# Down weights quantised in the first FFN tiles, keys projected a tile ahead, scaling on GpSimd, first loads reordered

## The chip, the cores and the metric

The kernel runs on the 8 cores of one Trainium2 chip, each core with its own part of the tokens and no exchange between cores. The metric is the time in device microseconds of the slowest core. A core has TensorE (PE) for matrix products, VectorE (DVE), ScalarE (ACT) and GpSimd (POOL) for elementwise work, SyncE (SP), which issues the transfers here, and 16 DMA engines between the main memory and the on-chip memory SBUF. PE writes to a second on-chip memory, PSUM.

## The reference

A transformer block on hidden states of 4 sequences of 4096 tokens with 1024 features, in float32:

```
n = layernorm(x)
q = softmax((n @ Wq.T + bq) @ Wfq.T + bfq)        # over all 1024 features
k = softmax((n @ Wk.T + bk) @ Wfk.T + bfk)
v = n @ Wv.T + bv
scores = q_h @ k_h.T  per head (16 heads of 64)
probs = scores / sum(scores)                        # linear attention
x = x + probs @ v
m = layernorm(x)
wq(w) = clip(round(w / mean|w|), -1, 1) * mean|w|   # three-valued weights
aq(x) = clip(round(x * 127 / max|x|), -128, 127) * max|x| / 127   # per token
y = x + aq(silu(aq(m) @ wq(Wgate).T) * (aq(m) @ wq(Wup).T)) @ wq(Wdown).T
```

Gate and up are 1024 to 4096, down is 4096 to 1024. Since attention is linear, only the sums of k·v and of k over all tokens are needed, for each head a 64 x 64 block and a column.

## The kernel before, in words

Each sequence is shared by two cores. A core takes 2048 tokens as its own (`x_own`, 16 tiles of 128) and reads the other half (`x_oth`) as well, since the sums need all 4096 tokens. It computes K and V for 32 tiles and Q, the FFN and the output for its own 16.

*Start.* Wk and Wfk are multiplied once to one matrix `wck` (in PSUM, copied out as `CKe`); a bias item `BK` is added to `bkc`. The weights come in 1024-column chunks through eight `stage` buffers and are cast to bf16 by DVE (even chunks) and ACT (odd ones).

*Slots.* A loop over 32 slots follows. Slot i holds, on PE, "items" of 16 matmuls of 512 columns into one of two PSUM banks of 1024 columns (`AB`): K of tile i, V of tile i, and in the own half (slots 16 to 31) Q of tile i - 16, in slots 4 to 12 one ninth of the combination of Wq and Wfq (`CQ`); besides these 8 transposes of the next normalised tile (`XT`), 8 of exp(Q) (`QT`) and 8 small products `KV` that add to the sums. DVE evicts K with its bias (L694), takes the maximum (L696), ACT takes the exponential (`ek`, L980), DVE the reciprocal of its sum (L711), and with that ACT evicts V (`vst`, L989). Q of the last three tiles (`DEFER`) comes after the slots.

*Weight units.* The FFN weights are 48 units of 128 x 2048 f32 (1 MB), 16 each for gate, up and down. Each unit is loaded twice: pass 1 takes the sum of absolute values on ACT (L280); once a matrix's mean is known (a matmul with ones, L302), pass 2 scales and rounds the unit on DVE (L271) and writes its sign as fp8 on ACT (L292). Units go through three buffers `wst`; a unit's load waits until the unit three before is done. Slots 3 to 15 carry 33 units, slots 16 to 31 carry 56, and the first two FFN tiles the last 7, which are down weights.

*FFN.* For each of 16 tiles: 8 pairs of gate and up products (`G`, `U`, L540) through two banks each, silu on ACT (L1042), the product with up on DVE (L932), the maximum, quantised values `hq` on ACT (L1059), 32 transposes (L505) through the one bank `T` to `hqT` (L1051), and the down product, 2 x 32 matmuls (L520), which stands one tile behind: after the gate and up products of tile t come the two halves of down of tile t - 1 with the transposes of the next input (`AT`) between.

Every engine runs its own list, written out in program order; a step waits for named events of other engines. What is queued behind a waiting step waits too. SP issues all loads and stores in one list.

## Time and profile before

| | us |
|---|---|
| median of 3 runs | 1246.35 (1242.31 to 1247.21) |
| the profiled execution's own time | 1242.09 |
| its span, slowest core (6) | 1240.6 |
| spans of all cores | 1236.2 to 1240.6 |
| PE busy in the span | 1113.9 |
| first matmul of the start | 16.37 |
| first K item | 60.89 |
| begin of slot 16 (K of tile 16) | 225.9 |
| last KV product | 467.8 |
| first gate product | 495.2 |
| third FFN tile begins | 597.4 |
| last FFN tile begins | 1171.3 |

The span runs from the first to the last instruction of one execution on the slowest core; the execution's own time is 1.5 us more. Rows of the timeline merge equal instructions that follow one another; the bracket at the end is the idle time before the first and what ended it. A busy PE is an engine with a matmul under way; matmuls are pipelined, so the mean of one is longer than the spacing. PEclk is the granted share of TensorE's clock.

### The profile page before, as it was taken

To read this page: it belongs to the slowest core of one execution; us is meant where nothing else is said; L and a number is where in the kernel's file an instruction comes from. 1 tells how busy PE (TensorE), PEld (TensorE's weight loads), DVE (VectorE), ACT (ScalarE), POOL (GpSimd) and SP (SyncE) were. 2 spreads that over 40 slices of the span, in tenths; PEclk is the share of its full clock that TensorE was granted. 3 is DMA by queue.
4 is the path that set the end of the run, shared out by engine and by line. 5 is a ranking of instruction groups with operands and counts; after the bars stand their busy time and mean duration, and the time that the engine had idled before them with its cause. 6 is when DMAs were issued, how large, how long until landed. Compare 5 with 4: busy or idle time off the path is not lost.

```text
span 1240.6 us, 14588 instructions; the slowest of 8 cores (1236.2 to 1240.6 us)
## 1 busy us (share of the span) xinstructions
PE 1113.9 (90%) x6014; PEld 540.2 (44%) x6054; DVE 677.7 (55%) x1214; ACT 558.9 (45%) x652; POOL 0.2 (0%) x4
## 2 busy tenths in 40 slices
...
GB/s 274 334 305 308 277 290 261 315 313 238 292 307 290 277 295 204 96 91 1 43 43 1 43 43 1 43 43 27 16 43 43 1 43 43 11 33 17 18 1 34
DMA packets 38578, 166.17 MB, mean 134 GB/s; under 512 B 4336, under 2 KB 4336, under 8 KB 30320
## 3 DMA queue, kind: packets, MB, share of 16 engines
...
## 4 chain that ended last, share of the span: by engine, by line
PE 66%; DVE 13%; DMA 11%; ACT 8%; issue 2%; SPq 1%; DVEq 0%; ACTq 0%
PE ps L540 33%; PE ps L520 18%; PE ps L366 9%; DMA wst<-wdT 5%; DVE wst L271 3%; DMA wst<-wgT 2%; PE ps L505 2%; DMA stage<-wfkT 2%; ACT wst L280 2%; DVE lg L694 2%; DVE nm L696 2%; DMA wst<-wuT 1%; ACT wdB L292 1%; PE ps L397 1%; DVE xh L675 1%
## 5 line engine op out<-in xcount | busy, mean ns | idle before, releaser
L540 PE MATMUL ps<-wg,aqT 128*128 128x512 fp8e4 x1024 | 245.0, 382 | 19.2 <-ACT silu L1042 15.4
L540 PE MATMUL ps<-wu,aqT 128*128 128x512 fp8e4 x1024 | 243.7, 381 | 2.7 <-DVE hmid L932 2.7
L1042 ACT ACTIVATE silu<-ps,l 128x512 f32<-128x512 f32 x128 | 87.6, 686 | 264.4 <-PE ps L540 226.9
L932 DVE SCALAR_TENSOR_TENSOR hmid<-ps,l,silu 128x512 f32<-128x512 f32 x128 | 95.8, 749 | 188.7 <-PE ps L540 160.4
L540 PEld LDWEIGHTS ps<-wu,aqT 128*128 128x128 bf16 x1024 | 100.6, 98 | 125.2 <-DVE hmid L932 3.5
L540 PEld LDWEIGHTS ps<-wg,aqT 128*128 128x128 bf16 x1024 | 97.7, 98 | 128.3 <-ACT silu L1042 17.8
L366 PE MATMUL ps<-wck,xT 128*128 128x512 bf16 x487 | 118.6, 394 | 18.7 <-ACT vst L989 16.7
L520 PE MATMUL ps<-wdA,hqT 128*128 128x512 fp8e4 x576 | 132.1, 384 | 0.0
L366 PE MATMUL ps<-wv,xT 128*128 128x512 bf16 x506 | 120.0, 390 | 6.5 <-ACT vst L989 5.8
L924 DVE SCALAR_TENSOR_TENSOR xr<-ps,hsc,xr 128x512 f32<-128x512 f32 x32 | 24.0, 751 | 173.3 <-PE ps L520 173.3
L1051 ACT ACTIVATE hqT<-ps 128x1024 bf16<-128x1024 f16 x64 | 65.5, 1024 | 92.9 <-PE ps L505 92.9
L520 PE MATMUL ps<-wdB,hqT 128*128 128x512 fp8e4 x448 | 101.9, 379 | 0.0
L280 ACT ACTIVATE wst<-wst 128x2048 f32<-128x2048 f32 x48 | 91.2, 1899 | 10.7 <-DMA wst<-wdT 10.5
L1059 ACT ACTIVATE hq<-hmid,hsc 128x1024 f16<-128x1024 f32 x64 | 68.3, 1136 | 60.6 <-DVE hsc L951 60.6
L520 PEld LDWEIGHTS ps<-wdA,hqT 128*128 128x128 bf16 x576 | 56.6, 99 | 66.6 <-issue 3.8
L271 DVE TENSOR_SCALAR wst<-wst,msum 128x2048 f32<-128x2048 f32 x48 | 61.2, 1281 | 43.9 <-DMA wst<-wgT 25.3
L366 PEld LDWEIGHTS ps<-wck,xT 128*128 128x128 bf16 x512 | 50.2, 101 | 75.6 <-ACT vst L989 17.8
L366 PEld LDWEIGHTS ps<-wv,xT 128*128 128x128 bf16 x512 | 50.4, 100 | 68.1 <-ACT vst L989 8.4
L938 DVE TENSOR_REDUCE hmx<-hmid 128x1 f32<-128x1024 f32 x64 | 78.1, 1220 | 2.2
L520 PEld LDWEIGHTS ps<-wdB,hqT 128*128 128x128 bf16 x448 | 43.9, 98 | 52.8
L366 PE MATMUL ps<-wcq,xT 128*128 128x512 bf16 x250 | 58.6, 385 | 3.2 <-DVE lg L694 2.8
L696 DVE TENSOR_REDUCE nm<-lg 128x1 f32<-128x1024 f32 x48 | 58.5, 1220 | 1.6
...
## 6 DMA issues: line engine op xcount, KB each, us to landing
...
stage<-wk SPq DMA_DIRECT2D x8, 512.0 KB, 12.4
...
```

The source lines that it names most:

```text
L271: dv(lambda e: e.tensor_scalar(b, b, msum[:, 4 + w:5 + w], ROUND32, op0=ALU.mult, op1=ALU.add), [at("wld", n), at("scale", w)], ("usc", n))
L280: ac(lambda e: e.activation(b, b, ACTF.Abs, bias=0.0, scale=1.0, accum_out=absc[:, k:k + 1]), [at("wld", n)], ("unit", n))
L366: pe(lambda e, h=h, c=c, l_=l_, r_=r_: e.matmul(AB[b][:, 512 * h:512 * h + 512], l_, r_, start=(c == 0), stop=(c == CH - 1)), (list(after) ...
L505: pe(lambda e, c=c, cc=cc: e.transpose(Th[:, c * 128:(c + 1) * 128], hq16[:, cc * 128:cc * 128 + 128], identh[...]), [at("hq", t, g), t_fr ...
L520: pe(lambda e, c=c: e.matmul(KB[1 + h], hqT[:, c * 128:c * 128 + 128], wd_rhs(c, h), start=(c == 0), stop=(c == 31)), [at("hqT", t, c // 8 ...
L540: pe(lambda e, c=c: e.matmul(out, a[:, c * 128:c * 128 + 128], w8[:, c * DI + 512 * oc:c * DI + 512 * oc + 512], start=(c == 0), stop=(c = ...
L696: dv(lambda e: e.reduce_max(nm[:, col:col + 1], o, axis=AX, negate=True), [at(*done)], done_max)
L932: dv(lambda e: e.scalar_tensor_tensor(hmid[:, 512 * oc:512 * oc + 512], U[oc % 2], l2[:, s + 6:s + 7], sl, op0=ALU.mult, op1=ALU.mult), [a ...
L938: dv(lambda e: e.tensor_reduce(hmx[:, s2 + k:s2 + k + 1], hmid[:, D * k:D * k + D], axis=AX, op=ALU.max, apply_absolute_value=True), [at(" ...
L1042: ac(lambda e: e.activation(silu[:, (oc % 2) * 512:(oc % 2) * 512 + 512], G[oc % 2], ACTF.Silu, bias=0.0, scale=l2[:, s + 5:s + 6]), [at(" ...
L1051: ac(lambda e: e.activation(hqT[:, g * D:(g + 1) * D], Th, ACTF.Copy, bias=-ROUND16, scale=1.0), [at("HT", t, g), at("down", t - 1, 1) if ...
L1059: ac(lambda e: e.activation(hq16[:, g * D:(g + 1) * D], hmid[:, g * D:(g + 1) * D], ACTF.Copy, bias=ROUND16, scale=hsc[:, s + 2:s + 3]), [ ...
```

## The change

- *Units.* Down weights leave the slots, except pass 1 of 8 units: slots 3 to 15 now carry the 32 pass-1 units of gate and up, slots 16 to 31 the 32 pass-2 units of gate and up and these 8 (3 units in slots 16 to 23, 2 after). FFN tile 0 carries the other 8 pass-1 units of down, tiles 1 to 3 carry 5, 5 and 6 pass-2 units; the mean of the down weights is taken at the start of tile 1. `wst` has four buffers in the slots, three in the FFN.
- *Scaling on Pool.* L271's operation moves from DVE's list to POOL's (`unit_gp`).
- *Down three tiles behind* (`LAG`). Down of tile t - 3 follows gate and up of tile t; `hqT` has three copies, and the x tiles six buffers. Down of tiles 13 to 15 comes at the end, after the last gate and up.
- *K a tile ahead.* K of tiles 0 and 1 comes before the slots; slot i has V of i, Q, CQ, K of i + 1, KV of i. Five Q items (`DEFER`) come late.
- *First loads.* Only the first 512 columns of `wfkT` are loaded with `wk`; the combination runs for these, then for the other half, j-major over eight banks. The biases come after the weights; bkc's addition waits for `biases`, the event of bv, which is the last of these loads.
- *bv.* It is added to x by Pool (`gp_xb`) instead of to `kvs` on DVE; the sums are copied by DVE (bank 0) and ACT (banks 1, 2).
- *Smaller.* The inverse root of tile 0 is taken by ACT; the down scale is taken when y is.

The list of DVE at the start, before, from the first transposed tile (xT) to the second; stage tiles are weight chunks, dS their events:

```order
L682 COPY xT<-ps 128x1024 [waits cPE]
L675 TENSOR_SCALAR xh<-xr,mv,rr 128x1024 [waits cAC]
L230 CAST wv<-stage 128x1024 [waits dS4]
L230 CAST wv<-stage 128x1024 [waits dS6]
L762 TENSOR_TENSOR bkc<-bkc,ps 128x1024
L682 COPY xT<-ps 128x1024 [waits cPE]
```

And after; the addition to bkc (L823) waits for dC1, the biases:

```order
L735 COPY xT<-ps 128x1024 [waits cPE]
L728 TENSOR_SCALAR xh<-xr,mv,rr 128x1024 [waits cAC]
L823 TENSOR_TENSOR bkc<-bkc,ps 128x1024 [waits dC1]
L265 CAST wv<-stage 128x1024 [waits dS0]
L747 TENSOR_TENSOR lg<-ps,bkc 128x1024 [waits cPE,cDV]
L751 TENSOR_REDUCE nm<-lg 128x1 [waits cDV]
L735 COPY xT<-ps 128x1024 [waits cPE]
L265 CAST wv<-stage 128x1024 [waits dS2]
```

In the new list the first K's eviction, the second xT and all casts of wv stand behind that wait; before, the casts of wv stood in front of the addition, which waited for no load.

The list of PE in a slot of the own half, before (wck is K, wv V, wcq Q):

```order
L366 MATMUL ps<-wck,xT 128x512 x16
L423 MATMUL ps<-identb,eq 128x128 x8
L366 MATMUL ps<-wv,xT 128x512 x16
L434 MATMUL ps<-vst,ek 128x129 x8
L366 MATMUL ps<-wcq,xT 128x512 x16
L414 MATMUL ps<-identb,xh 128x128 x8
L366 MATMUL ps<-wck,xT 128x512 x16
```

And after:

```order
L401 MATMUL ps<-wv,xT 128x512 x16
L448 MATMUL ps<-identb,eq 128x128 x8
L401 MATMUL ps<-wcq,xT 128x512 x16
L401 MATMUL ps<-wck,xT 128x512 x16
L459 MATMUL ps<-vst,ek 128x129 x8
L439 MATMUL ps<-identb,xh 128x128 x8
```

K now is the last of the three items and belongs to the next tile; V comes first.

The list of ACT in a slot of the own half, before (ek is exp(K), vst the eviction of V, eq exp(Q), wg a Sign):

```order
L292 ACTIVATE wg_67<-wst,cst 128x2048
L980 ACTIVATE ek,zk<-lg,nm 128x1024 [waits cDV,cPE]
L292 ACTIVATE wg_67<-wst,cst 128x2048 [waits cDV]
L989 ACTIVATE vst<-ps,rz 128x8x128 [waits cPE,cDV]
L996 ACTIVATE vst<-rz 128x8
L292 ACTIVATE wg_67<-wst,cst 128x2048 [waits cDV]
L665 ACTIVATE lnv<-mv,cst 128x1 [waits cDV]
L669 ACTIVATE rr<-lnv 128x1 [waits cAC]
L1004 ACTIVATE eq<-lg,nm 128x1024 [waits cDV]
L292 ACTIVATE wg_67<-wst,cst 128x2048 [waits cDV] x2
```

And after; the Signs wait for Pool (cGP):

```order
L337 ACTIVATE wg_67<-wst,cst 128x2048 [waits cGP] x2
L1043 ACTIVATE ek,zk<-lg,nm 128x1024 [waits cDV]
L1052 ACTIVATE vst<-ps,rz 128x8x128 [waits cPE,cDV]
L1059 ACTIVATE vst<-rz 128x8
L324 ACTIVATE wst,absc<-wst 128x2048 [waits dW1]
L718 ACTIVATE lnv<-mv,cst 128x1 [waits cDV]
L722 ACTIVATE rr<-lnv 128x1 [waits cAC]
L1068 ACTIVATE eq<-lg,nm 128x1024 [waits cDV,cPE]
L337 ACTIVATE wg_67<-wst,cst 128x2048 [waits cGP] x2
```

Four units to a slot have become three, exp(K) of the next tile stands at the end of the slot right ahead of V's eviction, and no unit stands between them.

The core of the diff:

```diff
-DEFER = 3
-NWST = 3
-NUA = 9
+DEFER = 5
+NWST = 4
+NWF = 3
+LAG = 3
+NXF = 6
...
-        chunks += [("wk", j, wnat), ("wfkT", j, wfT)]
-    chunks += [("wvT", j, wv) for j in range(CH)]
+        chunks += [("wk", j, 0, D, wnat), ("wfkT", j, 0, 512, wfT)]
+    chunks += [("wfkT", j, 512, 512, wfT) for j in range(CH)]
+    chunks += [("wvT", j, 0, D, wv) for j in range(CH)]
...
-    units = [(1, w, u) for w in range(3) for u in range(16)]
-    units += [(2, w, u) for w in range(3) for u in range(16)]
+    units = [(1, w, u) for w in range(2) for u in range(16)]
+    own = [(2, w, u) for w in range(2) for u in range(16)]
+    for u in range(8):
+        own[5 * u + 4:5 * u + 4] = [(1, 2, u)]
+    units += own
+    NA = len(units)
+    units += [(1, 2, u) for u in range(8, 16)] + [(2, 2, u) for u in range(16)]
...
-    def unit_dv(n):
+    def unit_gp(n):
         ps_, w, u = units[n]
         if ps_ == 2:
             b = wslot(n)
-            dv(lambda e: e.tensor_scalar(
+            gp(lambda e: e.tensor_scalar(
...
+        left, slots = (32 - n0, TQ - i) if i < TQ else (NA - n0, TKV - i)
+        k = 0 if i < 3 else -(-left // slots)
+        slot_units[i] = list(range(n0, n0 + k))
...
+    for h in range(2):
         for j in range(CH):
...
+            for mi in range(CH):
                 pe(lambda e, j=j, mi=mi, h=h: e.matmul(
-                    wide[mi - 4][:, 512 * h:512 * h + 512],
+                    ps[:, 512 * mi:512 * mi + 512],
                     wnat[:, j * D + mi * 128:j * D + mi * 128 + 128],
                     wfT[:, j * D + 512 * h:j * D + 512 * h + 512],
                     start=(j == 0), stop=(j == CH - 1)),
-                   [at("CKe", mi - 4)] if j == 0 and h == 0 else (),
-                   ("CK", mi) if (h == 1 and j == CH - 1) else None)
+                   [cast_of("wk", j), cast_of("wfkT", j, 512 * h),
+                    at("CKe", mi, 0) if h and j == 0 else None],
+                   ("CK", mi, h) if j == CH - 1 else None)
...
+    for i in range(TKV):
+        pe_v(i)
...
+        if i in cq_slot:
+            pe_cq(cq_slot[i])
         if i in mean_at:
             mean_pe(mean_at[i], t_free[0])
             t_free[0] = at("mean", mean_at[i])
+        if i == TKV - 1:
+            pe_q(late_q[0])
+        elif i:
+            pe_k(i + 1)
+        pe_kv(i)
         if i + 2 < TKV:
             pe_xt(i + 2)
...
     def pe_down(t, h):
         for c in range(32):
-            pe(lambda e, c=c: e.matmul(
-                KB[1 + h], hqT[:, c * 128:c * 128 + 128], wd_rhs(c, h),
+            b, o = hqT_at(t, c)
+            pe(lambda e, c=c, b=b, o=o: e.matmul(
+                KB[1 + h], b[:, o:o + 128],
+                wd8[:, c * D + 512 * h:c * D + 512 * h + 512],
                 start=(c == 0), stop=(c == 31)),
-               [at("hqT", t, c // 8), at("unit", 95),
+               [at("hqT", t, c // 8), at("unit", len(units) - 1),
                 at("y", t - 1, h) if t else None],
...
+        if t == 1:
+            mean_pe(2, t_free[0])
+            t_free[0] = at("mean", 2)
...
-        if t >= 1:
-            pe_down(t - 1, 0)
+        if t >= LAG:
+            pe_down(t - LAG, 0)
         if t + 1 < TQ:
             pe_at(t + 1)
-        if t >= 1:
-            pe_down(t - 1, 1)
-    for g in range(4):
-        pe_ht(TQ - 1, g)
-    pe_down(TQ - 1, 0)
-    pe_down(TQ - 1, 1)
+        if t >= LAG:
+            pe_down(t - LAG, 1)
+    for t in range(TQ - LAG, TQ):
+        if t == TQ - 1:
+            for g in range(4):
+                pe_ht(t, g)
+        pe_down(t, 0)
+        pe_down(t, 1)
...
+    for n in range(8):
+        load_chunk(n)
+    sp("dC2", b8[:, 0:CH], bk8.ap())
+    sp("dC2", b8[:, CH:2 * CH], bq8.ap(), (), ("b8",))
+    for n in range(8, NK):
+        load_chunk(n)
     sp("dC0", identb[...], id_b.ap())
     load_x(0)
+    load_bias("bfk", bkc, None)
     load_x(1)
-    for n in range(16, 20):
+    for n in range(NK, NK + 4):
         load_chunk(n)
     load_x(2)
-    for n in range(20, 24):
+    for n in range(NK + 4, NV):
         load_chunk(n)
     load_x(3)
-    qn = [24]
+    load_bias("bfq", bqc, None)
+    load_bias("bv", bvb, ("biases",))
...
+    for mi in range(CH):
+        cke(mi, 0)
...
-       [at("BK"), at("const")], ("BKe",))
+       [at("BK"), at("biases")], ("BKe",))
+    for n in range(NK, NK + 2):
+        cast_chunk(n)
+    dv_tk(0)
     dv_xte(1)
+    for n in range(NK + 2, NK + 4):
+        cast_chunk(n)
     dv_stats(2)
     ac_r(2)
-    dv_xh(2)
+    dv_tk(1)
+    for n in range(NK + 4, NV):
...
+        dv_rz(i)
+        if i + 2 < TKV:
+            dv_xh(i + 2)
         if i - 1 in slot_q:
             dv_qte(slot_q[i - 1])
...
+        if 0 < i < TKV - 1:
+            dv_tk(i + 1)
...
+    ac_ek(0)
+    ac_ek(1)
...
+        if 0 < i < TKV - 1:
+            ac_ek(i + 1)
...
+    def gp_xb(t):
+        gp(lambda e: e.tensor_tensor(xf(t), xf(t), bvb[...], op=ALU.add),
+           [at("x2in", t), at("biases")], ("xb", t))
+    for i in range(TKV):
+        for n in slot_units[i]:
+            unit_gp(n)
+        if i == TKV - 2:
+            gp_xb(0)
+    gp_xb(1)
+    for t in range(TQ):
+        if t + 2 < TQ:
+            gp_xb(t + 2)
+        for n in ffn_units.get(t, []):
+            unit_gp(n)
```

## Rows read from the trace of the kernel before

**Rows 1.** Page, section 1: busy us, share of span, instructions by engine.

```profile
PE 1113.9 (90%) x6014; PEld 540.2 (44%) x6054; DVE 677.7 (55%) x1214; ACT 558.9 (45%) x652; POOL 0.2 (0%) x4
```

**Rows 2.** Windows: stretch, its us, busy us of each engine, PEclk, DMA share, GB/s.

```profile
4.00:52.00 48.00, 27.99 (x114) 11.25 (x117) 15.72 (x23) 14.30 (x17) 0.00 (x0) 1.00 0.97 321
...
225.90:467.80 241.90, 193.08 (x1074) 95.59 (x1093) 168.47 (x208) 172.44 (x185) 0.00 (x0) 0.93 0.90 292
...
467.80:495.20 27.40, 12.04 (x75) 6.47 (x73) 23.90 (x52) 8.17 (x8) 0.00 (x0) 0.69 0.55 194
...
495.20:597.40 102.20, 79.40 (x384) 35.53 (x385) 51.90 (x104) 39.66 (x38) 0.00 (x0) 0.94 0.17 57
...
597.40:1171.30 573.90, 573.90 (x3122) 279.38 (x3121) 296.89 (x650) 195.11 (x221) 0.00 (x0) 1.00 0.10 29
...
1171.30:1240.60 69.30, 62.11 (x321) 29.41 (x318) 15.23 (x21) 17.95 (x20) 0.00 (x0) 0.94 0.06 23
```

**Rows 3.** Timeline of PE, first slots: start, us, engine, line, operation, tiles, count, idle.

```profile
60.89 3.40 PE L366 MATMUL ps<-wck,xT 128*128 128x512 bf16 x15
...
100.21 6.05 PE L366 MATMUL ps<-wfT,wnat 128*128 128x512 bf16 x15 [4.61 <-ACT wfT L232]
...
110.46 3.62 PE L366 MATMUL ps<-wck,xT 128*128 128x512 bf16 x15
```

**Rows 4.** Timeline of PE, own half: the longest stall, one dense slot.

```profile
297.25 3.09 PE L366 MATMUL ps<-wck,xT 128*128 128x512 bf16 x7 [11.79 <-ACT vst L989]
...
393.69 0.61 PE L414 MATMUL ps<-identb,xh 128*128 128x128 bf16 x8
...
397.70 0.61 PE L423 MATMUL ps<-identb,eq 128*128 128x128 bf16 x8
...
402.06 3.61 PE L366 MATMUL ps<-wcq,xT 128*128 128x512 bf16 x15
...
405.52 0.61 PE L414 MATMUL ps<-identb,xh 128*128 128x128 bf16 x8
```

**Rows 5.** Waits, 225 to 470 us: engine and line, releaser, us, times, longest.

```profile
DVE wst L271 <- DMA wst<-wgT: 25.3, 6, 14.4
```

**Rows 6.** Groups of DVE by form: busy us, mean ns, idle before, releaser.

```profile
L271 DVE TENSOR_SCALAR wst<-wst,msum 128x2048 f32<-128x2048 f32 x48 | 61.2, 1281 | 43.9 <-DMA wst<-wgT 25.3 <-DMA wst<-wdT 11.8 <-DMA wst<-wuT 6.7
...
L696 DVE TENSOR_REDUCE nm<-lg 128x1 f32<-128x1024 f32 x48 | 58.5, 1220 | 1.6
...
L656 DVE BATCH_NORM_STATS2 bnst<-xr 128x6 f32<-128x512 f32 x64 | 40.7, 678 | 0.0
...
L675 DVE TENSOR_SCALAR xh<-xr,mv,rr 128x1024 bf16<-128x1024 f32 x32 | 25.9, 810 | 41.7 <-ACT rr L669 41.7
...
L694 DVE TENSOR_TENSOR lg<-ps,bqc 128x1024 f32<-128x1024 f32 x16 | 19.2, 1200 | 5.7 <-PE ps L366 5.0 <-ACT eq L1004 0.7
...
L687 DVE COPY eqT<-ps 128x1024 bf16<-128x1024 bf16 x16 | 10.9, 681 | 0.0
```

**Rows 7.** Groups of ACT by form, 225.9 to 467.8 us.

```profile
L292 ACT ACTIVATE wg<-wst,cst 128x2048 fp8e4<-128x2048 f32 x16 | 31.7, 1997 | 13.9 <-DVE wst L271 13.9
...
L980 ACT ACTIVATE ek<-lg,nm 128x1024 bf16<-128x1024 f32 x17 | 19.5, 1145 | 10.0 <-DVE nm L696 9.8
...
L1004 ACT ACTIVATE eq<-lg,nm 128x1024 bf16<-128x1024 f32 x13 | 14.8, 1142 | 9.0 <-DVE nm L696 9.0
```

**Rows 8.** Timeline of PE, first FFN tile and its end.

```profile
535.00 3.59 PE L540 MATMUL ps<-wg,aqT 128*128 128x512 fp8e4 x8 [7.61 <-ACT silu L1042]
...
544.07 1.90 PE L540 MATMUL ps<-wg,aqT 128*128 128x512 fp8e4 x8 [3.01 <-DVE aqT L911]
```

**Rows 9.** Chain of waits, last FFN tile: start, us, what.

```profile
1200.75 13.81 PE ps L520 x64
```

**Rows 10.** Groups of ACT by form, whole span.

```profile
L1042 ACT ACTIVATE silu<-ps,l 128x512 f32<-128x512 f32 x128 | 87.6, 686 | 264.4 <-PE ps L540 226.9 <-DVE nw L863 36.0 <-DVE bn L875 1.5
...
L1051 ACT ACTIVATE hqT<-ps 128x1024 bf16<-128x1024 f16 x64 | 65.5, 1024 | 92.9 <-PE ps L505 92.9
```

More of the change, by code:

```diff
@@ L201, in ac, with gp @@
         P.put("scalar", fn, after, done)
+    def gp(fn, after=(), done=None):
+        P.put("gpsimd", fn, after, done)
     def sp(sem, out, in_, after=(), done=None):
@@ L288, in unit_ac @@
             if w == 1 and u == 0:
-                after += [at("cast", 39), at("cast", 38)]
-            if w == 2 and u == NUA:
+                after += [at("cast", len(chunks) - 1),
+                          at("cast", len(chunks) - 2)]
+            if w == 2 and u == 0:
                 after += [at("Q", TQ - 1)]
@@ L489, in pe_ctx @@
                 start=(k == 0), stop=(pr in (2, 5, 7))),
-               [at("eld", t), at("kvs"), at("kvd"), free] if k == 0 else (),
+               [at("eld", t), at("kvs", 0), at("kvs", 2), free]
+               if k == 0 else (),
                ("ctx", t, part) if pr in (2, 5, 7) else None)
@@ L549, in build_nc @@
             pe_half(t, oc, G[b], wg8,
-                    gfree[b] + [at("aqT", t), at("unit", 79)], ("G", t, oc))
+                    gfree[b] + [at("aqT", t), at("unit", WL)], ("G", t, oc))
             pe_half(t, oc, U[b], wu8, ufree[b], ("U", t, oc))
             gfree[b], ufree[b] = [at("silu", t, oc)], [at("h", t, oc)]
+            if t == 0 and oc < 2:
+                pe_qt(late_q[3 + oc])
             if t >= 1 and oc < 4:
```

520 lines of the change are left out of this document (256 added, 264 removed).

## The prediction

> **What bounds the kernel now.** I read the page's busy shares first: PE is busy for 90% of the span, so not much over a tenth can go, and POOL does nothing [rows 1]. Then the span cut at the stages [rows 2]. From 597 to 1171 us, thirteen FFN tiles, PE has no idle time: 44.1 us a tile, nothing to win. The idle time lies in the own half of attention (225.9 to 467.8: PE 193.1 us busy of 241.9, the DMA engines 90% busy at 292 GB/s), in the seam between attention and FFN (12.0 of 27.4, with DVE busy 23.9) and in the first two FFN tiles (79.4 of 102.2). In the own half the waits name the cause: DVE's scaling of the weight units (L271) sat idle for 25.3 us until gate weights landed [rows 5], and PE's longest stall, 11.79 us, is for ACT's eviction of V, which stands behind the units on ACT [rows 4]. There 56 units of 1 MB pass through three buffers, 4.3 us each. The tiles' stalls are the same units once more: 7.61 us of PE behind a silu [rows 8] that stands on ACT behind a unit, which DVE scales only after a layer norm.
>
> **Own half: 56 units become 40, in four buffers, K a tile ahead.** A slot with Q takes PE 393.69 to 405.52 = 11.8 us when dense [rows 4]; without Q (402.06 to 405.52 = 3.46) and its transposes (0.61 on the row, partly overlapped) I take 7.9. Counted from K of tile 16, as the window is, the new program has one K with its small items (4.4), 11 slots with Q (16 to 26), four without, and slot 31 with V, Q and no K (7.4): 4.4 + 130 + 31.6 + 7.4 = 173 us if PE sets the pace. Three other things can.
> Transfers: in slots 16 to 23 a slot moves 3 units, a tile of x and a store, 3.15 + 0.52 + 0.26 = 3.93 MB; at 292 / 0.90 = 324 GB/s that is 12.1 us. All 40 units with their x and stores are 51 MB, 158 us, so transfers bind only in the 3-unit slots.
> The loop of DVE and ACT: after exp(K) DVE runs xh 0.81, eq copy 0.68, two statistics 1.36, Q's bias and maximum 1.20 + 1.22 [rows 6]; ACT then runs exp(Q) 1.14, two Signs 4.0 and the next exp(K) 1.15 [rows 7]. That is 11.6, with the scalar steps and seven handovers put at 0.8 it is 12.4. In a slot with two units it is 10.4, under PE's 11.8.
> So I take 12.5 for the eight 3-unit slots: 4.4 + 8 × 12.5 + 3 × 11.8 + 31.6 + 7.4 = 179 us against 241.9: **-63**.
> Pool has no row for a wide operation. From below its price is DVE's own 1.28 us for the same unit [rows 6]; from above no row limits it. I take 2.5, twice DVE's, which is also DVE's plain rate (1.22 us for 1024 elements in L696). Until its 32 units fill the stage (32 × 5.5 = 176 us) Pool hides behind PE, since ACT takes the units at fixed places and four buffers hold 1.6 slots' worth; the upper end, 9 us a unit, is a rival below.
>
> **Shared port.** xh takes 810 ns for 1024 f32 elements where L696 takes 1220 for as many [rows 6], and it heads the loop above. No run here shows DVE and Pool side by side. The Trainium skill, SBUF — State Buffer, "Who interferes with whom", says that DVE's two-port modes use the pair of ports that Pool works through, held for a whole instruction, the other engine blocked. By that rule xh can wait for a whole Pool unit, and the sum would be that of the second rival.
>
> **The start.** Combining begins on halves of wfkT, 6.3 MB instead of 8.4 MB plus 1.6 MB of biases. DMA moves 321 GB/s there [rows 2], so the last chunk of the first half is in near 22 us. PE needs 64 + 64 + 16 matmuls (31 us at the 13.81 / 64 = 0.216 of rows 9) and a few us for evictions between the halves: K(0) starts near 48, against 60.89 [rows 3]. But what is late next is DVE: its addition to bkc, formerly free of a wait for transfers, now waits for all biases, and bv is the last of 16.3 MB: 16.3 / 0.321 + 2 = 53 us. Behind that addition stand K(0)'s eviction, xT of tile 1, the casts of wv. With the rows' durations: bkc 1.2, cast 0.7, K(0) 2.4, xT 0.7, so K(1) starts near 57.5 and, PE having idled, ends near 62; exp(K0) on ACT comes after the last wv casts near 63.6; K(1)'s eviction 63.7 to 66.2; two casts; V(0) near 67.5. From there 7.9 a slot gives V(4) and CQ(0) done, K(5) next, near 106, against 110.46, since the old 4.61 us stall at CQ(0) and the slow matmuls behind it go [rows 3]: **-4**, between -17 (the waits cost nothing) and +5. Tiles 5 to 15 run dense in both: 0.
>
> **The seam.** Five late Q items instead of three now fill PE while DVE works, bv leaves the kvs chain (Pool adds it to x), and ACT shares the kvs copies. But DVE, busy 23.9 of 27.4 us, gains two Q evictions (4.8) and loses about 6 (the sums with bv, the Newton steps of tile 0), and a five-Q chain of evict, exp, transpose, copy is serial: 24.5 us, **-3**, between -8 and +4. PE's transposes moved into FFN tile 0 cost 0.9 there.
>
> **FFN.** Tiles 0, 1 and 2 lose their down products (13.8 us a tile [rows 9]): 44.1 - 13.8 = 30.3 of PE work, without the transposes of hq in tile 0. They also lose the cover at the tile's end: before, only tile 0 shows what that gap costs, 3.01 us until aqT [rows 8]. Now three tiles have it, the first with the mean of the down weights in it. Units: Abs in tile 0, then Pool and Sign in tiles 1 to 3; per step of some 4 us ACT needs silu 0.69 + hqT 1.02 [rows 10] + Sign 2.0 [rows 7] = 3.7, tight but without DVE in the chain. 34 + 33.2 + 33.2, then twelve tiles of 44.1 (3 to 14), 43 for tile 15, two covered downs 27.6, and the old tail from 1214.4 on, 26.2 (its transposes still alternate with one bank): 726 against 102.2 + 573.9 + 69.3 = 745: **-19**, between -24 and -5 if Sign units stall silu as before.
>
> **Sum.** -63 - 4 - 3 - 19 = -89. The profiled span of 1240.6 becomes 1151.5; the run's own time was 1.5 above its span, so 1153 for such a run. The median shown, 1246.35, is 4.3 above the profiled run, so I predict 1155.
>
> **Rivals.**
> 1. Pool sets the pace. From 5.5 us a unit the own half grows by 32 us for each further us; at 8.3 the 89 us are gone, at 9 us it is 1153 + 112 = 1265, slower, and tiles 1 to 3 would be late as well. For it: POOL's only rows are four memsets of one column, so nothing shows its rate [rows 1]. Against: DVE does the unit in 1.28, ACT in 2.0 [rows 6, 7]; it would need seven times DVE's time. 0.05.
> The Trainium skill, GPSIMD Engine Reference, section 3.1, gives 4497 ns for a two-input add of 2048 f32 elements and calls one-input operations about line rate in 4.1; by the first figure, an estimate for the heavier operation, the sum would not change.
> 2. Pool holds DVE up. If xh waits for a Pool unit in each 3-unit slot, up to 2.5 us, and half of that in the others, and x additions and residual sums collide in the FFN, the cost is 8 × 2.5 + 3 × 1.2 and some us more: 1155 + 25 = 1180; with a slower Pool, 4 us, 1200. For it: xh heads the loop that sets these slots. Against: in 2-unit slots DVE has 3 us to spare. The 12.5 above leaves 0.1 us for it. 0.17.
> 3. The own half stays on transfers: units go on at 4.3 us as now. 40 × 4.3 = 172 us, under the 179 taken, so this costs nothing; it counts only if the rate falls below 51 MB / 179 us = 285 GB/s, just under the present 292 with its gaps: 1155 to 1175, inside the forecast.
> 4. The reordered start pays in full, or the loop runs at PE's pace: -13 and -6, 1136 or less. 0.10. That DVE waits for biases landing last speaks against the first.
>
> **Numbers.** Forecast, 1135 to 1175: 0.66. Rival 2: 0.17. Rival 4: 0.10. Rival 1: 0.05, of it 0.04 slower than before by over 0.5%. A loss elsewhere that leaves the time as it is: 0.02. For the range I take 1128 to 1192. Within 0.5% means within 6 us, about what a measurement of this kernel can tell from no change. Faster 0.94, same 0.02, slower 0.04.
>
> **What would show it.** K(0) near 48 but V(0) only after 65, with DVE idle before the bkc addition until bv; own half 170 to 190 us with PE's clock near 1 and no wait over 3 us; Pool units of 2 to 4 us; L728 (xh) either at 0.8 us or stretched; FFN tiles 0 to 2 of about 34 us with one 3 us gap each; tail unchanged at 26 us. The prediction is wrong if Pool's units exceed 5.5 us, if PE waits for silu in tiles 1 to 3, or if the own half stays over 200 us.

## The result, and the profile after

The changed kernel takes 1185.12 us (median of 4 runs, 1180.03 to 1187.14), beside 1246.78 for the kernel before in the same job: ratio 0.950, 95% interval 0.946 to 0.954. The direction and the range (1128 to 1192) held; the forecast of 1155 was 30 us too low, and the time lies above its inner band of 1135 to 1175. From section 1 of its page, which answers to [rows 1]:

```profile
PE 1107.9 (94%) x6054; PEld 537.7 (46%) x6054; DVE 632.4 (54%) x1156; ACT 556.5 (47%) x668; POOL 133.1 (11%) x68
```

PE does the same work in a span of 1178.5 us instead of 1240.6. The span cut at the same stages, columns as in [rows 2]:

```profile
4.00:52.00 48.00, 39.30 (x168) 15.90 (x169) 18.24 (x31) 14.38 (x26) 0.00 (x0) 1.00 0.99 302
233.20:405.80 172.60, 171.95 (x1051) 88.35 (x1050) 118.23 (x158) 134.07 (x154) 64.52 (x33) 1.00 0.93 305
405.80:432.40 26.60, 19.66 (x108) 9.39 (x105) 21.50 (x37) 11.38 (x18) 7.95 (x4) 0.87 0.49 162
432.40:551.00 118.60, 98.40 (x515) 46.27 (x516) 73.63 (x148) 72.37 (x72) 30.96 (x15) 0.94 0.56 182
```

| stage | before | predicted | after |
|---|---|---|---|
| start to K(16) | 225.9 | 222 | 233.2 |
| own half, K(16) to k-v products of tile 31 | 241.9 | 179 | 172.6 |
| seam | 27.4 | 24.5 | 26.6 |
| FFN to the end | 745.4 | 726 | 746.1 |

All of the gain is the own half. The start lost 7 us where I had seen 4 won, and the 19 us of the FFN did not come.

**Own half.** PE works 171.95 of 172.60 us. One slot of three units in PE's timeline, against [rows 4]:

```profile
291.49 3.62 PE L401 MATMUL ps<-wck,xT 128*128 128x512 bf16 x16
...
295.85 3.62 PE L401 MATMUL ps<-wv,xT 128*128 128x512 bf16 x16
299.31 0.61 PE L448 MATMUL ps<-identb,eq 128*128 128x128 bf16 x8
299.75 3.62 PE L401 MATMUL ps<-wcq,xT 128*128 128x512 bf16 x16
303.21 2.97 PE L401 MATMUL ps<-wck,xT 128*128 128x512 bf16 x13
```

From key projection to key projection it is 303.21 - 291.49 = 11.72 us, with no idle time in brackets. The operation that took DVE's place, in the groups of POOL by form (whole span), and xh in the groups of DVE (own half alone):

```profile
L315 POOL TENSOR_SCALAR wst<-wst,msum 128x2048 f32<-128x2048 f32 x48 | 95.3, 1984 | 454.9 <-DMA wst<-wgT 282.3 <-DMA wst<-wdT 123.7 <-DMA wst<-wuT 43.9
```
```profile
L728 DVE TENSOR_SCALAR xh<-xr,mv,rr 128x1024 bf16<-128x1024 f32 x15 | 16.4, 1097 | 0.0
```

A unit takes Pool 1.98 us and Pool waits for transfers in between. xh went from 0.81 [rows 6] to 1.10 us on average, and PE does not see it.

**Start.** PE's first slots, against [rows 3], and DVE's addition to bkc from its groups:

```profile
48.74 3.61 PE L401 MATMUL ps<-wck,xT 128*128 128x512 bf16 x16 [0.88 <-DVE xT L735]
...
64.88 4.94 PE L401 MATMUL ps<-wck,xT 128*128 128x512 bf16 x16 [12.08 <-DVE xT L735]
74.31 5.30 PE L401 MATMUL ps<-wv,xT 128*128 128x512 bf16 x16 [4.49 <-ACT ek L1043]
...
116.67 6.33 PE L401 MATMUL ps<-wck,xT 128*128 128x512 bf16 x16 [4.20 <-ACT vst L1059]
```
```profile
L823 DVE TENSOR_TENSOR bkc<-bkc,ps 128x1024 f32<-128x1024 f32 x1 | 1.2, 1223 | 10.7 <-DMA bvb<-bv 10.7
```

K(0) starts 12 us sooner than before, and then PE stands for 12 us behind DVE's wait for bv. The wait holds the transfers too: the next weight load needs a stage buffer that a cast of wv, behind the addition on DVE, has to free. The waits of the DMA queue (0 to 62 us: releaser, us, times, longest) have

```profile
SPq L230 <- DVE wv L265: 19.1, 1, 19.1
```

A second wait of PE follows at K(5). ACT's timeline shows where it is from:

```profile
112.01 1.91 ACT L324 ACTIVATE wst<-wst 128x2048 f32<-128x2048 f32 x1 [2.77 <-DMA wst<-wgT]
...
113.92 1.13 ACT L1043 ACTIVATE ek<-lg,nm 128x1024 bf16<-128x1024 f32 x1
```

The third unit of slot 3 has not landed, and the exponential of K(4) stands behind it on ACT.

**FFN.** Tiles 0 to 3 take 42.3, 39.6, 36.5 and 45.1 us instead of 34, 33.2, 33.2 and 44.1; every later one 44.1 as before, and the tail 26.2. In tile 0, ACT's timeline and then PE's:

```profile
457.54 1.91 ACT L324 ACTIVATE wst<-wst 128x2048 f32<-128x2048 f32 x1 [8.84 <-DMA wst<-wdT]
...
459.45 0.67 ACT L1107 ACTIVATE silu<-ps,l 128x512 f32<-128x512 f32 x1
```
```profile
460.17 3.54 PE L575 MATMUL ps<-wg,aqT 128*128 128x512 fp8e4 x8 [3.50 <-ACT silu L1107]
...
474.28 0.58 PE L347 MATMUL ps<-msum,ones 128*128 128x1 f32 x2 [3.68 <-DVE msum L342]
```

ACT stands on the fourth down unit. Its load is queued behind the stores of the last Q tiles: the waits of the DMA queue (400 to 450 us) and its timeline have

```profile
SPq L230 <- DVE eqT L740: 30.8, 4, 12.2
```
```profile
446.93 2.67 SPq L230 DMA_DIRECT2D wst<-wdT  x3
```

The queue can issue it only after the last copy of a Q tile, which the change moved into this FFN tile. The buffer that it needs is free only from about 441.5, when the first of the sums is done; so some 5 us of the wait are the queue's (to 446.9), and the rest follows from where the sums stand on ACT. PE in tile 1:

```profile
509.11 1.90 PE L575 MATMUL ps<-wu,aqT 128*128 128x512 fp8e4 x8 [3.20 <-DVE hmid L993]
...
514.35 3.27 PE L575 MATMUL ps<-wg,aqT 128*128 128x512 fp8e4 x8 [2.89 <-DVE aqT L963]
```

The hmid that PE waits for is late because DVE's layer norm is. POOL's and DVE's timelines side by side:

```profile
495.58 2.35 POOL L1147 TENSOR_TENSOR xr<-xr,bvb 128x1024 f32<-128x1024 f32 x1
500.81 2.13 POOL L315 TENSOR_SCALAR wst<-wst,msum 128x2048 f32<-128x2048 f32 x1 [2.88 <-DMA wst<-wdT]
504.35 1.97 POOL L315 TENSOR_SCALAR wst<-wst,msum 128x2048 f32<-128x2048 f32 x1 [1.41 <-DMA wst<-wdT]
```
```profile
495.96 2.25 DVE L896 TENSOR_TENSOR xr<-xr,tmp 128x256 f32<-128x256 f32 x1
...
501.57 1.37 DVE L911 SCALAR_TENSOR_TENSOR nw<-l,nw 128x1 f32<-128x1 f32 x1
...
503.17 0.16 DVE L917 TENSOR_TENSOR l<-l,nw 128x1 f32<-128x1 f32 x1
...
504.44 1.89 DVE L917 TENSOR_TENSOR l<-l,nw 128x1 f32<-128x1 f32 x1
```

An operation on one column takes 0.16 us at 503.17 and 1.89 at 504.44, and ends when Pool's unit does (504.35 + 1.97 = 506.32). With a second L896 (1.08 us at 490.78) the four rows are 5.2 us over their usual times.

### The profile page after: what moved, and what is told of

Read it like the earlier page. It is cut to its first block, busy times and chain, and to the rows that moved or that the text cites. A ratio compares the mean times of both kernels' runs of the same rounds, so it can differ in the third digit from the quotient of the medians.

```text
span 1178.5 us, 14678 instructions; the slowest of 8 cores (1172.5 to 1178.5 us)
## 1 busy us (share of the span) xinstructions
PE 1107.9 (94%) x6054; PEld 537.7 (46%) x6054; DVE 632.4 (54%) x1156; ACT 556.5 (47%) x668; POOL 133.1 (11%) x68
## 4 chain that ended last, share of the span: by engine, by line
PE 77%; DMA 8%; DVE 7%; ACT 4%; issue 2%; SPq 1%; POOL 1%; DVEq 0%; ACTq 0%; POOLq 0%
PE ps L575 34%; PE ps L551 19%; PE ps L401 19%; PE ps L541 2%; DMA wst<-wgT 2%; DMA stage<-wfkT 2%; DMA bvb<-bv 2%; SPq L230 1%; PE ps L459 1%; DMA wst<-wdT 1%; PE ps L439 1%; DMA wst<-wuT 1%; DMA xr<-x_own 1%; DVE hmid L993 1%; ACT wst L324 1%
## 5 line engine op out<-in xcount | busy, mean ns | idle before, releaser
L993 DVE SCALAR_TENSOR_TENSOR hmid<-ps,l,silu 128x512 f32<-128x512 f32 x128 | 95.9, 749 | 179.8 <-PE ps L575 150.4
L315 POOL TENSOR_SCALAR wst<-wst,msum 128x2048 f32<-128x2048 f32 x48 | 95.3, 1984 | 454.9 <-DMA wst<-wgT 282.3
L401 PE MATMUL ps<-wv,xT 128*128 128x512 bf16 x512 | 117.4, 383 | 4.5 <-ACT ek L1043 4.5
L324 ACT ACTIVATE wst<-wst 128x2048 f32<-128x2048 f32 x48 | 91.2, 1900 | 17.0 <-DMA wst<-wdT 11.5
L551 PE MATMUL ps<-wd,hqTa 128*128 128x512 fp8e4 x384 | 86.9, 387 | 0.0
L1147 POOL TENSOR_TENSOR xr<-xr,bvb 128x1024 f32<-128x1024 f32 x16 | 37.8, 2366 | 414.4 <-DMA xr<-x_own 414.4
L551 PE MATMUL ps<-wd,hqTb 128*128 128x512 fp8e4 x320 | 70.5, 380 | 0.0
L747 DVE TENSOR_TENSOR lg<-ps,bkc 128x1024 f32<-128x1024 f32 x32 | 39.2, 1224 | 49.5 <-PE ps L401 45.8
L551 PEld LDWEIGHTS ps<-wd,hqTa 128*128 128x128 bf16 x384 | 38.1, 100 | 45.9 <-issue 3.2
```

The lines of the kernel that those rows point to most:

```text
L315: gp(lambda e: e.tensor_scalar(b, b, msum[:, 4 + w:5 + w], ROUND32, op0=ALU.mult, op1=ALU.add), [at("wld", n), at("scale", w)], ("usc", n))
L324: ac(lambda e: e.activation(b, b, ACTF.Abs, bias=0.0, scale=1.0, accum_out=absc[:, k:k + 1]), [at("wld", n)], ("unit", n))
L401: pe(lambda e, h=h, c=c, l_=l_, r_=r_: e.matmul(AB[b][:, 512 * h:512 * h + 512], l_, r_, start=(c == 0), stop=(c == CH - 1)), (list(after) ...
L551: pe(lambda e, c=c, b=b, o=o: e.matmul(KB[1 + h], b[:, o:o + 128], wd8[:, c * D + 512 * h:c * D + 512 * h + 512], start=(c == 0), stop=(c ...
L747: dv(lambda e: e.tensor_tensor(o, b, bias[...], op=ALU.add), after, done)
L993: dv(lambda e: e.scalar_tensor_tensor(hmid[:, 512 * oc:512 * oc + 512], U[oc % 2], l2[:, s + 6:s + 7], sl, op0=ALU.mult, op1=ALU.mult), [a ...
```

## The experiments

One table for all, from the slowest core's trace: when the k-v products of tile 15 start, from there to those of tile 31, on to the first FFN matmul, and the first four FFN tiles (us); then the time as a ratio to the kernel before. In `before` and `before_pool` V(16) stands ahead of KV(15), the k-v products of tile 15, and in `keys_late` K(16) stands behind them, so that these rows do not hold quite the same items as the others. Stages of one kernel differ between its cores, the start of KV(15) by up to 9 us, the own half of `before` and `before_pool` and single tiles by 6 to 8; so some readings have the median of the eight cores beside them.

| kernel | KV(15) at | own half | seam | tiles 0, 1, 2, 3 | ratio (95%) |
|---|---|---|---|---|---|
| before | 234.9 | 232.3 | 28.0 | 48.9, 53.4, 44.1, 44.1 | 1 |
| after | 236.6 | 168.8 | 27.0 | 42.3, 39.6, 36.5, 45.1 | 0.950 (0.946 to 0.954) |
| before_pool | 236.1 | 219.4 | 29.1 | 38.0, 47.0, 44.1, 44.1 | 0.975 (0.973 to 0.977) |
| dve_scales | 238.1 | 189.3 | 27.6 | 41.6, 49.2, 50.4, 59.6 | 0.999 (0.995 to 1.003) |
| pool_twice | 237.0 | 172.0 | 31.5 | 42.0, 48.2, 47.5, 47.6 | 0.972 (0.970 to 0.974) |
| keys_late | 235.5 | 172.7 | 28.2 | 41.0, 37.9, 38.6, 46.9 | 0.954 (0.952 to 0.956) |
| bfk_own | 228.3 | 169.0 | 29.3 | 41.0, 38.0, 40.8, 45.8 | 0.945 (0.943 to 0.946) |
| early_abs | 239.1 | 167.7 | 26.4 | 34.8, 34.8, 38.2, 46.1 | 0.946 (0.943 to 0.949) |
| pool_gate | 236.3 | 167.8 | 30.5 | 41.0, 38.2, 38.0, 47.0 | 0.952 (0.950 to 0.955) |
| fewer_early | 229.0 | 176.1 | 25.7 | 41.2, 40.5, 40.2, 45.8 | 0.952 (0.950 to 0.954) |
| combined | 221.1 | 175.5 | 29.6 | 35.0, 39.5, 38.5, 46.5 | 0.942 (0.938 to 0.946) |
| tuned | 219.4 | 169.4 | 27.6 | 34.8, 33.8, 36.6, 45.8 | 0.926 (0.924 to 0.927) |

### What Pool is worth: before_pool, dve_scales

In the kernel before, scaling moved to Pool and nothing else:

```diff
-            dv(lambda e: e.tensor_scalar(
+            gp(lambda e: e.tensor_scalar(
```

> The kernel before, with one part of the change alone: the scaling of the 48 units on Pool instead of DVE, everything else as it was (56 units through three buffers in the own half, down products one tile behind). Theory: before, the own half was bound by the way of a unit through three buffers (load, scale, Sign, next load), and by its transfers; Pool's 1.98 us in place of 1.28 lengthens that way by 0.7 us, but takes the scaling out of DVE's loop and lets it run as soon as a load lands. Own half 241.9 less 5 to 15 us, FFN tiles 0 and 1 within 5 us: time about 1230 us (1215 to 1240), so Pool alone is a small part of the 62 us and works only together with fewer units and a fourth buffer. Rival: Pool alone brings most of it, since DVE's loop set the slots before as well: under 1205. Other rival: no gain at all, 1243 or more.

The own half lost 12.9 us (9.5 by the median of the cores), as expected; FFN tiles 0 and 1 lost 17.3, which I had put at 5, and so the time, 1211 us, is below the range expected. In the changed kernel, scaling moved back to DVE:

```diff
+        for n in us[0:1]:
+            unit_dv(n)
...
-        for n in slot_units[i]:
-            unit_gp(n)
```

> The changed kernel with the scaling of all 48 units back on DVE (1.28 us each), in the own half one unit each behind the copy of Q's transposes, behind the statistics and at the end of the slot; the additions of bv stay on Pool. Theory: DVE's and ACT's loop sets the slots as soon as it exceeds PE's 11.7 us. In the 3-unit slots it grows by 3 x 1.28 = 3.8 us from about 11.6, to 15; in 2-unit slots by 2.6 to 13; DVE also waits for a unit's load with the next K behind it. Own half 172.6 + 8 x 3.5 + 8 x 1 = about 209 us (195 to 225); FFN tiles 1 and 2 change by less than 3 us (DVE gains 1.28 a unit but no longer stands behind Pool): time about 1185 + 36 = 1221 (1207 to 1240). Rival: the 69 us of the own half come from moving 16 units out of it and from the fourth buffer, Pool is worth little: own half under 185 us, time under 1197.

All of the gain is gone, but not where I expected: own half +20.5 (I had said about +36; its 189.3 us lie between the theory's 195 and the rival's 185), FFN tiles 1 to 3 +38.0 (I had said under 3 for tiles 1 and 2). One step of tile 2, on DVE, ACT and PE:

```profile
583.08 1.28 DVE L315 TENSOR_SCALAR wst<-wst,msum 128x2048 f32<-128x2048 f32 x1
```
```profile
584.39 2.00 ACT L345 ACTIVATE wd<-wst,cst 128x2048 fp8e4<-128x2048 f32 x1 [8.66 <-DVE wst L315]
586.30 1.25 ACT L1124 ACTIVATE silu<-ps,l 128x512 f32<-128x512 f32 x2
```
```profile
587.02 3.60 PE L583 MATMUL ps<-wg,aqT 128*128 128x512 fp8e4 x8 [7.61 <-ACT silu L1124]
```

DVE takes the unit only behind the layer norm, ACT's Sign waits 8.66 us for it, silu stands behind Sign, and PE waits 7.61: the stall of [rows 8] again. Together the two kernels split the own half. With DVE scaling, what else the change does there is worth 232.3 - 189.3 = 43 us (38 by the medians): 40 units instead of 56, four buffers instead of three, the order of K and V, and one item of PE fewer in the stretch, 3.5 us. How much of it is the units and how much the fourth buffer was not tried. Pool is worth 13 with 56 units and 20 with 40.

### Is Pool's length on the path: pool_twice

```diff
+            gp(lambda e: e.tensor_scalar(
+                b, b, 1.0, 0.0, op0=ALU.mult, op1=ALU.add),
+               [at("us1", n)], ("usc", n))
```

> The changed kernel with every unit on Pool followed by a second operation of the same shape (times 1, plus 0), so 4.0 us a unit instead of 1.98. Theory: Pool is off the path in the own half (32 x 4.0 = 128 us of 173), and the operations of DVE that it can hold up there (xh, 16 of them) have room: own half 173 to 178 us. In FFN tiles 1 to 3 it holds DVE's additions of two operands in SBUF and the layer norm for up to one more operation each, and Sign units come later: tiles 1 and 2 each 1 to 4 us longer. Time about 1185 + 6 = 1191 (1186 to 1198). Rival: the shared port sets the own half's pace through xh: each 3-unit slot longer by 2 us or more, time over 1201. Other rival: Pool's length does not matter at all, 1185 within 2 us.

At 4.0 us a unit the own half grows by 3.2 us. xh there (groups of DVE, 237 to 409 us) is now nearly twice the 0.81 us of [rows 6], and still all but hides:

```profile
L731 DVE TENSOR_SCALAR xh<-xr,mv,rr 128x1024 bf16<-128x1024 f32 x14 | 21.5, 1535 | 0.0
```

So the shared port does not set the pace of the own half, though the time (1208 us) is what that rival gave. The seam (+4.5 us; +2.9 by the medians) and FFN tiles 1 and 2 (+8.6 and +11.0) make it, more than I expected there. POOL, DVE and PE in tile 1, and the product L996 over tiles 0 to 3 (ns least/median/most):

```profile
511.29 1.90 POOL L318 TENSOR_SCALAR wst<-wst 128x2048 f32<-128x2048 f32 x1
513.17 1.97 POOL L315 TENSOR_SCALAR wst<-wst,msum 128x2048 f32<-128x2048 f32 x1
```
```profile
507.17 1.98 DVE L934 TENSOR_SCALAR tmp<-xr,mv 128x1024 f32<-128x1024 f32 x1
...
511.43 1.76 DVE L920 TENSOR_TENSOR l<-l,nw 128x1 f32<-128x1 f32 x1
513.23 1.91 DVE L914 SCALAR_TENSOR_TENSOR nw<-l,nw 128x1 f32<-128x1 f32 x1
515.18 0.15 DVE L917 TENSOR_SCALAR nw<-nw 128x1 f32<-128x1 f32 x1
```
```profile
523.84 3.60 PE L578 MATMUL ps<-wu,aqT 128*128 128x512 fp8e4 x8 [10.71 <-DVE hmid L996]
```
```profile
L996 DVE SCALAR_TENSOR_TENSOR hmid<-ps,l,silu x32: 741/750/753, 447.8 to 611.9; 128x512 f32<-128x512 f32 x32
```

Each two-operand step of the inverse root now waits until the Pool operation under way ends; the one-operand step (0.15) never does, and L996, which reads PSUM, does not either. The centring of the layer norm (L934, one wide operand) is stretched as xh is: 0.75 us when Pool is idle.

### Keys a tile ahead: keys_late

```diff
+        if i >= TQ:
+            pe_k(i)
...
+        if i > TQ:
+            pe_kv(i - 1)
```

> The changed kernel, with the projection of keys a tile ahead undone in the own half alone: from slot 16 on PE runs K(i) first, then the transposes of the last Q, V(i), the k-v products of the tile before, Q(i) and the transposes of the next x, as the kernel before did; DVE and ACT take the logits and the exponential of K(i) at the slot's start. Theory (my loop): from the end of K, DVE's logits and maximum (2.45 us), ACT's exponential (1.35), the reciprocal and V's eviction (1.3) take some 6.3 us with handovers until V's bank is free for the next K; PE has 8.3 us of other work there in slots with a Q item, 4.8 in those without. So K ahead is worth nothing in slots 16 to 26 and some 1.5 us in each of slots 27 to 31: own half (KV(15) to KV(31)) 168.8 us + 7 = about 176, time 1185 + 7 (1185 to 1197). Rival: the order of K and V is what makes the own half dense, as large a part as Pool: 2 us or more in every slot, time over 1210.

The slots with Q are 11.8 us long, as dense as after. Those without Q, where the theory had 1.5 us each, are dense too:

```profile
374.31 3.62 PE L401 MATMUL ps<-wck,xT 128*128 128x512 bf16 x16
...
382.14 3.62 PE L401 MATMUL ps<-wck,xT 128*128 128x512 bf16 x16
```

From K to K it is 7.8 us, as in the changed kernel. The own half of the table is 3.9 us longer, but K(16), 3.5 us, stands inside it here and ahead of it there. From KV(14) to the first FFN matmul both kernels have the same items: 206.8 us here and 205.0 in the changed kernel, by the medians of the cores. The ratio is 0.4% higher, and the intervals overlap. So neither the theory's 7 us nor its place is there: beside Pool and four buffers, keys ahead is worth nothing that these runs resolve.

### The start: bfk_own, fewer_early

```diff
-    load_bias("bfk", bkc, None)
+    load_bias("bfk", bkc, ("bfk",), "dC3")
...
-       [at("BK"), at("biases")], ("BKe",))
+       [at("BK"), at("bfk")], ("BKe",))
```

> The changed kernel, with the first key bias (bfk) signalled by a semaphore of its own, so that the addition to bkc (L823) waits for bfk alone and no longer for bv. Theory: in the changed kernel this addition stood idle 10.7 us until bv landed at 60.0 us, and K(1) and V(0) start at 64.9 and 74.3 because of it. Without the wait the addition runs near 49.5, K(1) starts near 54, and V(0) is bound by the last chunk of wvT, near 60 to 62. Four to five us are then lost again where the gate units and the last chunks of wfqT are waited for (slots 3 to 5), since transfers do not come sooner by as much: K(5) near 108 to 111 instead of 116.7, time about 1185 - 7 = 1178 us (1175 to 1181). Rival: transfers alone set the next point (wfqT, then the first units at 104.4), so that the wait was only cover: K(5) stays at 115 to 117 and the time within 3 us of the changed kernel's 1185.

```profile
56.84 3.63 PE L401 MATMUL ps<-wck,xT 128*128 128x512 bf16 x16 [2.80 <-DVE xT L735]
66.27 6.42 PE L401 MATMUL ps<-wv,xT 128*128 128x512 bf16 x16 [5.80 <-ACT ek L1043]
...
109.38 5.31 PE L401 MATMUL ps<-wck,xT 128*128 128x512 bf16 x16 [3.83 <-ACT vst L1059]
```

K(1) and V(0) come 8 us sooner (V(0) not at the 60 to 62 expected: it waits for ACT's exponential), K(5) at 109.4 as expected, and KV(15) is 8.3 us earlier (8.9 by the medians). The ratio is 0.6% lower, at the edge of the intervals.

```diff
-        k = 0 if i < 3 else -(-left // slots)
+        k = -(-left // slots) if i >= TQ else \
+            0 if i < 3 else 1 if i == 3 else left // slots
```

> The changed kernel, with fewer units in the first slots that have any: 1 instead of 3 in slot 3, then 2 (slots 4 to 9) and 3 (slots 10 to 15) instead of 3 first and 2 later. Theory: the 4.20 us for which PE stood at K(5), and the low clock behind it (6.33 instead of 3.6 us), come from ACT standing 2.77 us on a unit load in slot 3 with the next exponential of K behind it. Both go: K(5) about 110 instead of 116.7, slots 10 to 15 stay dense: time 1185 - 6 = 1179 (1176 to 1182). Rival: ACT then stands on a load in slot 4 or 5 instead, or the three units in slots 13 to 15, which have no CQ item beside them (7.8 us), make PE wait there: 1183 or more.

The stall at K(5) went (KV(15) 7.6 us earlier, 5.9 by the medians), and the own half gave most of it back (+7.3; +3.9 by the medians). With three units left for each of the last short slots, PE waits in slot 16 for the mean of the weights, which needs the last of these units:

```profile
240.28 0.38 PE L347 MATMUL ps<-msum,ones 128*128 128x1 f32 x2 [3.27 <-DVE msum L342]
```

The time is the same; the rival was right.

### The FFN: early_abs, pool_gate

```diff
+    for n in late_units[NWF:2 * NWF]:
+        unit_load(n)
+    for t in late_q[3:]:
+        store_eq(t)
...
     for t in late_q[2:]:
+        if t == late_q[4]:
+            for n in ffn_units[0][:NWF]:
+                unit_ac(n)
         ac_eq(t)
```

> The changed kernel, with the first three of the eight absolute sums of the down weights run by ACT in the seam (ahead of its last Q exponential, where it sat idle for 7.3 us) and the loads of the next three units issued ahead of the stores of the last two Q tiles. Theory: FFN tile 0 takes 42.3 us instead of 34 because ACT stands 8.84 us on a unit load (issued at 446.9, landed at 457.5) with silu of step 4 behind it, and because the mean of the down weights then comes late (3.68 us of PE at the tile's end). Both go: tile 0 about 35 to 36 us, tile 1 up to 2 us shorter (PE did not start it at the low clock for as long); time about 1185 - 8 = 1177 (1174 to 1180). Rival: the tile is bound by DVE's and ACT's chain itself (layer norm of the next tile behind hmid), and the wait is only moved: tile 0 stays over 40 us, time within 3 us of 1185.

Tile 0 takes 34.8 us, near the 34 that I had predicted for the change itself, and tile 1 34.8 (35.0 and 36.2 by the medians, against 41.7 and 37.9). The ratio is 0.4% lower, with overlapping intervals. The edit moves three sums into the seam as well as the loads on the queue; which of the two brings how much was not tried.

```diff
-            unit_gp(n)
+            unit_gp(n, at("r2", t + 1) if t in (1, 2) and k > 2 else None)
```

The Signs of these units come later on ACT as well (not shown).

> The changed kernel, with Pool's fourth and later units of FFN tiles 1 and 2 held back until DVE has done the last step of the inverse root for the next tile (L917), and ACT's Signs of these tiles one step later accordingly. Same operations on every engine. Theory: DVE's operations with two operands in SBUF (the x addition L896, the inverse root's L911 and L917, also the centring L931) stand still while a Pool unit runs: in tile 1 of the changed kernel they took 5.2 us more than their usual times, and PE waited 3.20 us for hmid. With the units held back these rows are at 0.56, 0.22 and 0.16 us again and the hmid stalls of tiles 1 and 2 (3.20 and 1.27 us, with the low clock behind them) shrink to under 1 us: tile 1 about 36 to 37, tile 2 about 35 us; time 1185 - 5 = 1180 (1177 to 1183). Rival: the layer norm is late for other reasons (the silu that waits behind Sign), or the held-back units make Signs late and the loads behind them: tiles 1 and 2 as long as now or longer, 1184 or more.

Its DVE rows, 474 to 560 us (ns least/median/most), and PE's:

```profile
L912 DVE SCALAR_TENSOR_TENSOR nw<-l,nw x6: 218/219/220, 500.5 to 539.8; 128x1 f32<-128x1 f32 x6
...
L918 DVE TENSOR_TENSOR l<-l,nw x6: 158/160/160, 501.0 to 540.3; 128x1 f32<-128x1 f32 x6
```
```profile
508.16 0.62 PE L532 MATMUL ps<-identh,aq 128*128 128x128 f16 x8 [0.85 <-ACT aq L957]
513.83 3.38 PE L576 MATMUL ps<-wg,aqT 128*128 128x512 fp8e4 x8 [5.05 <-DVE aqT L964]
```

No row of the layer norm is stretched, and the hmid stalls of tiles 1 and 2 are gone. But the held-back Signs stand on ACT ahead of aq, so aqT comes 2.2 us later than in the changed kernel (5.05 against 2.89): theory and rival both hold, and cancel.

### Together: combined, tuned

`combined` is bfk_own, early_abs, pool_gate and fewer_early, with the last casts of wv ahead of K(1)'s logits.

> The changed kernel with four edits together: the semaphore of its own for bfk, the early absolute sums with their loads ahead of the last two stores, Pool's units held back in FFN tiles 1 and 2, fewer units in the first slots; and the last two casts of wv on DVE ahead of the logits of K(1). Theory: the stalls lie one behind the other on PE, so the gains add up, but for what transfers take back in the first 120 us: 7 + 5 to 9 + 5 + 5 + 3 = 25 to 29, less a few: 1185 - 23 = 1162 us (1156 to 1167). Rival: in the first 120 us transfers of wq, wfqT and the first units set the time whatever is reordered, only the FFN gains stay: 1172 or more.

1169.6 us, above the 1156 to 1167 expected. KV(15) came 15.5 us earlier, but the slot behind it took 18.3 us, with a wait for the weights' mean as in fewer_early (4.04 us). Transfers had gone slack before: the windows of `combined`, then of `tuned`, 140 to 150 us:

```profile
140.00:150.00 10.00, 10.00 (x60) 5.05 (x59) 6.54 (x9) 6.43 (x9) 0.00 (x0) 1.00 0.56 184
```
```profile
140.00:150.00 10.00, 10.00 (x55) 4.77 (x53) 6.18 (x9) 7.97 (x12) 0.00 (x0) 1.00 1.00 343
```

`tuned` keeps the queue full (units 1, 3 in nine slots, 2, 1, 1) and puts the held-back Signs behind aq:

```diff
+            (0, 0, 0, 1, 3, 3, 3, 3, 3, 3, 3, 3, 3, 2, 1, 1)[i]
...
+            k = oc if t == 3 else (9, 0, 1, 2, 9, 9, 3, 4)[oc]
```

> The combined kernel, mended where its trace showed a loss: units 1 in slot 3, 3 in slots 4 to 12, then 2, 1 and 1 (it had 2 in slots 4 to 9, where transfers fell to 184 to 249 GB/s, and stood 7 us at slot 15 for the units then missing); and in FFN tiles 1 and 2 the Signs of the held-back units stand behind aq of the next tile (they stood ahead of it and made aqT 2.2 us and the transposes 0.85 us late). Theory: KV(15) stays near 221 and the slot behind it goes from 18.3 to about 11.4 us: -6; tiles 1 and 2 from 39.5 and 38.5 to about 36.5 each: -5; 1169.6 - 10 = 1160 us (1155 to 1165). Rival: in the first 230 us the bytes set the time (units wait wherever they stand), only the FFN part comes: 1165 or more.

1150.5 us, ratio 0.926: faster than expected, and 2.6% faster than the changed kernel (0.9255 / 0.9501). The slot behind KV(15) is 11.4 us long, tiles 0 to 2 are 34.8, 33.8 and 36.6, near the 34 + 33.2 + 33.2 of the prediction.

## Why the prediction was right, and where not

- **What bounds the kernel.** Right: the gain is where [rows 2] showed idle time and DMA at its limit. Of its causes, fewer units in four buffers (not tried apart) weigh most and Pool second; keys ahead shows nothing in keys_late.
- **Why the range held.** The four terms missed by -6, +11, +2 and +20 us; the own half's surplus hid a part, and the range was wide enough for the rest. By its own terms the sum gives 1157 (1153 + 4.3), not the 1155 that I wrote.
- **Own half, -63.** The mechanism was right; the term was mis-sized: -69. The eight 3-unit slots took 11.5 to 12.2 us, most 11.7, PE's pace, not 12.5. That part of rival 4 came true.
- **Pool.** 1.98 us a unit against 2.5 taken; even 4.0 costs the own half only 3 us, near the nothing that I had for any unit up to 5.5 us. Rival 1 is out.
- **Start, -4.** Measured +7. The chain was named rightly (K(0) at 48.7, DVE idle until bv), but bv landed at 60.0 instead of 53. I took 321 GB/s from [rows 2], and the same stretch now ran at 302 with the DMA engines 99% busy, which by the same sum gives 56; the last 0.35 MB or so then took 4 us (154 GB/s from 56 to 58 us, 20 from 58 to 60). Why the rate fell is open. After V(0) I counted 7.9 us a slot and no wait. Slot 0 has no K and is shorter, but slot 3's units, late for the same reason, cost 4.2 us of PE at K(5), and the K behind that took 6.33 us instead of 3.62. bfk_own shows the first wait, fewer_early the second.
- **Seam, -3.** Measured -0.8.
- **FFN, -19.** This is the step that failed: "34 + 33.2 + 33.2", one gap of 3 us a tile, is 18 us short. The gap at the tile's end is there as predicted (2.89 us). I had counted ACT's busy time a step, but not the queue that the units come through, though the kernel was described so that what is queued behind a waiting step waits too: the late Q tiles, moved into FFN tile 0, hold the unit loads on SP (early_abs, with three sums moved as well, gives tile 0 back, 42.3 to 34.8). And the sum has no term for Pool's interference in these tiles; rival 2 named the residual sums there, but not the one-column steps.
- **Rival 2** had the mechanism and the band (1180 to 1200) but put most of the cost in the wrong place; that the time fell into its band is chance, since the stalls below are some 5 of the 30 us. In the own half xh was stretched at a cost of 3 us at most (pool_twice); in FFN tiles 1 and 2 the layer norm was, for PE stalls of 3.20 and 1.27 us, which pool_gate removed. The Trainium skill, SBUF — State Buffer, "Who interferes with whom", says beside what I had cited that a DVE instruction with two SBUF inputs contends with a GpSimd one that reads SBUF. The trace agrees: such rows wait (0.16 to 1.89 us), those with one operand in PSUM (L993, 0.74 to 0.75 us) do not.
- The clock adds to these stalls: the granted clock is 0.94 over tiles 0 to 2. From 474.5 to 478 us, after PE had stood for 3.68 us, it was 0.50, the lower of its two levels (1.2 GHz), and the first one or two groups of matmuls behind a stall took up to 3.6 us instead of 1.9 (460.17 above), which I had not priced.
